# Head attention of one pair moved into the rotary attention of the next pass

**Trace summary.** How to read it: one execution, slowest core, us unless ns; L and a number is a source line. 1 busy time by engine, 2 the same in 40 slices (tenths; PEclk the granted TensorE clock), 3 DMA queues, 4 the chain that set the end, 5 groups by cost and what they waited for, 6 DMA issues and landing times. The chain is left out here.

```text
span 6568.0 us, 94244 instructions
## 1 busy us (share of the span) xinstructions
PE 4758.0 (72%) x36064; PEld 2835.9 (43%) x36064; DVE 3699.6 (56%) x10712; ACT 1783.1 (27%) x2547; POOL 1787.4 (27%) x2620
## 2 busy tenths in 40 slices
PE   5979797979788786958668478477487585674774
PEld 3444444454445453634334345335244343443453
DVE  3545454555555554645564764755665756647647
ACT  2333333323233332423123132041131131230310
POOL 2132222222222223433222321330331232223213
PEclk9788878989898887978768678687588587786886
DMA  4000000000000001730000000000000000000000
GB/s 147 1 21 1 21 1 21 1 21 4 18 7 15 11 11 45 226 106 15 0 17 10 0 22 5 2 25 0 8 19 0 14 14 0 19 9 0 24 4 3
DMA packets 140813, 146.44 MB, mean 22 GB/s; under 512 B 30958, under 2 KB 124848, under 8 KB 139848
## 3 DMA queue, kind: packets, MB, share of 16 engines
q1 hardware_dynamic: 113192, 93.50, 4.8%
q0 software_dynamic: 18432, 37.79, 1.9%
q10 hardware_dynamic: 8736, 8.91, 0.4%
HBM read 70.22 MB, written 61.51 MB: 20 GB/s over the span
## 5 line engine op out<-in xcount | busy, mean ns | idle before, releaser
L743 DVE CUSTOM_DVE_ANT_0 twin<-twin,w_mask_row 128x512 f32<-128x512 f32 (+3 forms) x2048 | 950.4, 522 | 575.5 <-PE twin L1624 569.1
L1642 PE MATMUL twin<-arena 32*128 32x128 f32 (+3 forms) x4096 | 782.2, 494 | 53.6 <-DVE arena L743 53.6
L1624 PE MATMUL twin<-arena 32*128 32x128 f32 (+3 forms) x4096 | 805.7, 530 | 21.1 <-DMA arena<-hres 14.2
L1343 ACT ACTIVATE arena<-twin 128x768 f32<-128x768 f32 (+1 forms) x544 | 478.3, 881 | 699.3 <-PE twin L1653 435.6
L1624 PEld LDWEIGHTS twin<-arena 32*128 32x128 f32 x4096 | 369.1, 213 | 435.1 <-issue 160.5
L1642 PEld LDWEIGHTS twin<-arena 32*128 32x128 f32 x4096 | 338.6, 193 | 232.1 <-issue 93.6
L659 POOL TENSOR_SCALAR ve<-mv 128x4 f32<-128x4 f32 x128 | 27.7, 216 | 1489.7 <-DVE mv L703 1489.2
L1577 PE MATMUL twin<-w_ident,b 128*128 128x128 f32 x320 | 86.1, 422 | 415.7 <-DVE b L724 415.7
L662 POOL TENSOR_SCALAR ve<-ssq 128x4 f32<-128x4 f32 x96 | 34.0, 354 | 1280.4 <-DVE ssq L1194 750.3
L583 POOL TENSOR_SCALAR_AFFINE_SELECT arena<-arena 128x256 f32<-128x256 f32 x352 | 153.0, 436 | 635.2 <-ACT arena L1343 634.9
L303 POOL DMA_INDIRECT sorted_x<-got,w_mo_first_slots x288 | 288.7, 1002 | 112.6 <-issue 86.5
(11 more groups left out here) (417 smaller groups left out, 10374.9 us busy)
## 6 DMA issues: line engine op xcount, KB each, us to landing
sorted_y<-arena SPq DMA_DIRECT2D x96, 256.0 KB, 2.8
sorted_x<-zeros ACTq DMA_DIRECT2D x2, 4096.0 KB, 20.0
a<-sorted_x SPq DMA_DIRECT2D x64, 128.0 KB
b<-sorted_x SPq DMA_DIRECT2D x64, 128.0 KB
hres<-sorted_x SPq DMA_DIRECT2D x64, 128.0 KB, 2.5
sorted_x<-got,w_mo_first_slots POOLq DMA_INDIRECT x288, 2.2
got<-sorted_y,back POOLq DMA_INDIRECT x288, 2.5
w_mo_wgu<-mo_wgu SPq DMA_DIRECT2D x1, 4096.0 KB
```

Of the source, the lines that this page charges most:

```text
L743: last = dve.tensor_tensor_reduce(s[:, e, at:at + w], s[:, e, at:at + w], W["mask_row"][:, T - w:T], -1.0, 3e38, ALU.add, ALU.min, into)
L1343: act.activation(at_pt[tag][n % len(at_pt[tag])][:, :, 0:w], twin[SLOT["scores_t", c, u] % 3][:, :, 0:w], ACT.Exp, scale=1.0 if tag == "l1 ...
L1624: last = pe.matmul(s[:, e, at:at + w], queries[r, P * i:P * (i + 1)], keys[r, 0:w], start=(at == 0), stop=True, skip_group_check=True)
L1642: last = pe.matmul(s[:, e, at:at + w], keys[r, P * m:P * (m + 1)], queries[r, P * m:T], start=(at == 0), stop=(tag == "l2"), skip_group_ch ...
```

**Timings so far.**

- time, median of 3 (lowest, highest): 6531.85 us (6524.68, 6552.43)
- the profiled execution: 6569.58 us, span 6568.0 us
- granted TensorE clock, mean: 0.806
- PE busy / DVE / ACT / POOL: 4758.0 us (72%) / 3699.6 us (56%) / 1783.1 us (27%) / 1787.4 us (27%)
- one pass of the second loop (layer norm of pass seven, 5659.6, to that of pass eight, 6117.3): 457.7 us

**Task.**

```python
def _rmsnorm(x, gamma):
    return gamma * x * jax.lax.rsqrt(jnp.mean(x * x, axis=-1, keepdims=True) + EPS)
...
def _L2_attn_ref(x, Wq, bq, Wk, bk, Wv, bv, Wo, bo):      # 16 heads of 8, tokens attend over tokens
    q, k, v = _rope(proj(Wq, bq), e), _rope(proj(Wk, bk), e), proj(Wv, bv)
    att = jnp.einsum('bhqd,bhkd->bhqk', q, k) / scale
    att = jax.nn.softmax(jnp.where(causal[None, None], att, -jnp.inf), axis=-1)
    y = jnp.einsum('bhqk,bhkd->bhqd', att, v)
    return y.transpose(0, 2, 1, 3).reshape(b, t, e) @ Wo + bo
...
def _L3_ffn_ref(x, ...):                                  # H = 16, HD = 8: within a token, heads attend over heads
    h = _rmsnorm(x, gamma1)
    q = (h @ Wq + bq).reshape(b, t, H, HD)
    k, v = jnp.split((((h @ Wdown + bdown) @ Wup + bup)).reshape(b, t, H, 2 * HD), 2, axis=-1)
    att = jnp.einsum('bthd,btgd->bthg', q, k) / np.sqrt(HD)
    out = jnp.einsum('bthg,btgd->bthd', jax.nn.softmax(att, axis=-1), v).reshape(b, t, D)
    x = x + (out @ Wo + bo)
    h2 = _rmsnorm(x, gamma2)
    gate = jax.nn.softmax(h2 @ Wg + bg, axis=-1)          # 8 experts
    return x + jnp.einsum('btd,edf,bte->btf', h2, We, gate)
...
x = x + _L2_attn_ref(_layernorm(x), ...)                  # rotary attention
x = x + _L2_ffn_ref(_layernorm(x), ...)                   # 8 experts, top 2
x = x + _L3_attn_ref(_layernorm(x), ...)                  # state-space layer
x = x + _L3_ffn_ref(_layernorm(x), ...)                   # head attention, then gated experts
```

**Modification.** The second loop now runs the rotary attention, the two layers behind it and only the front of layer eight (norm, query, key and value products) for one pair. The rest of layer eight for that pair follows in the next pass. All sixteen products of 2048 elements are Pool's, put between the masks of the rotary attention; DVE sums each in two halves at fixed steps of the attention; the softmax stands at fixed steps too. The output product, second norm, gate and experts (`finish`) follow the rotary attention. Tensors that wait over the pass boundary lie in weights that are no longer used. The pairs are shifted by one (pair 0 comes last), the first pass does the head part on unset data, and a third loop of one pass (`finish_alone`) does the head part of the last pair. The 32 row fetches move from the rotary attention into the state-space layer, in front of its last norm.

```diff
...
-PARTS = ((0, 4), (4, 8))
+PARTS = ((0, 4), (4, 8), (8, 9))
...
+        spent = W["mo_wgu"]
+        ht_q = [W["l0_wo4"], absorbed_q[:]]
+        ht_o = ht_q
+        ht_kv = [W["l0_cs_feat"].rearrange("p s (u c) -> p (s u) c", u=2),
+                 spent[:, 7168:8192].rearrange("p (t c) -> p t c", t=NT)]
+        ht_sc = [spent[:, 1024 * q:1024 * (q + 1)].rearrange("p (t h g) -> p t h g", t=NT, h=H) for q in PAIR]
+        ht_pr = [spent[:, 2048 * (i + 1):2048 * (i + 2)] for i in range(2)]
+        ht_sm = [spent[:, 6144 + 128 * q:6272 + 128 * q].rearrange("p (s c) -> p s c", s=2) for q in PAIR]
+        ht_norm = [spent[:, 6400 + 12 * q:6412 + 12 * q].rearrange("p (s t) -> p s t", s=3) for q in PAIR]
+        ht_f = [absorbed_o[:].rearrange("p g d -> p (g d)"), spent[:, 6424:6936]]
+        ht_x = [W["l0_w1"].rearrange("p (t d) -> p t d", t=NT), W["l0_w2"]]
+        ht_res = [W["l0_wk4"], W["l0_wq4"]]
...
-                            sp.dma_start(back[:].rearrange("p q c -> p (q c)"), returns[bass.ds(pair + 1, 1)].rearrange(
+                            sp.dma_start(back[:].rearrange("p q c -> p (q c)"), returns[bass.ds(pair + 2, 1)].rearrange(
...
-                        if last == LAYERS:
+                            sp.dma_start(dst, ht_x[q]).then_inc(sg["x_stored"], 16)
...
+                        def product(m):
+
+                            phase, q, t = m // (2 * NT), m // NT % 2, m % NT
+                            if m >= 2:
+                                pool.wait_ge(sg["f_read"], m - 1)
+                            kv = ht_kv[q][:, t]
+                            if phase == 0:
+                                pr = ht_pr[m % 2].rearrange("p (h g d) -> p h g d", h=H, g=H)
+                                left = ht_q[q][:, t].rearrange("p (h d) -> p h d", h=H).unsqueeze(2)
+                                right = kv[:, 0:D].rearrange("p (g d) -> p g d", g=H).unsqueeze(1)
+                                shape = [P, H, H, DH]
+                            else:
+                                pool.wait_ge(sg["f_exp"], q + 1)
+                                pr = ht_pr[m % 2].rearrange("p (h d g) -> p h d g", h=H, d=DH)
+                                left = ht_sc[q][:, t].unsqueeze(2)
+                                right = kv[:, D:2 * D].rearrange("p (g d) -> p d g", g=H).unsqueeze(1)
+                                shape = [P, H, DH, H]
+                            pool.tensor_tensor(pr, left.broadcast_to(shape), right.broadcast_to(shape),
+                                               ALU.mult).then_inc(sg["f_pool"], 1)
...
-                            pool.wait_ge(sg["m_back"], 16)
+
+                        def l2_masks():
                             for c in range(QUARTETS):
                                 for u in range(STEPS_OF):
                                     mask("l2", c, u)
-                                fetch_rows(pool, sg, range(HG * c, HG * (c + 1)))
...
+                                    if u == 1 and c < HEAD_QUARTETS:
+                                        product(4 + 2 * c)
+                                if c < HEAD_QUARTETS:
+                                    product(5 + 2 * c)
...
+                        if first == L2_ATTENTION:
+                            l2_clear()
+                            product(0)
+                            product(1)
+                        if first == LAYERS:
+                            for m in range(4 * NT):
+                                product(m)
+                            finish_norms()
...
-                        for layer in range(first, last):
+                        for layer in range(first, min(last, LAYERS)):
                             for of_layer, kind in enumerate(norms_of_layer[layer]):
-                                if (layer, of_layer) == (LAYERS - 1, 2):
-                                    head_products()
+                                if (layer, of_layer) == (LAYERS - 2, 2):
+                                    pool.wait_ge(sg["m_back"], 16)
+                                    fetch_rows(pool, sg, range(2 * SLOTS_OF_SEQ))
...
                             if layer == L2_ATTENTION:
-                                pool.wait_ge(sg["rstd_ready"], n)
+                                product(2)
+                                product(3)
                                 l2_masks()
+                            if layer == L2_ATTENTION + 1:
+                                finish_norms()
...
+                            for m in range(2):
+                                take(m, 0)
+                                take(m, 1)
...
+                            take(2, 0)
+                            take(2, 1)
 
                             def beside(c, u):
-                                pass
+                                if (c, u) in TAKE_STEP:
+                                    take(*TAKE_STEP[c, u])
+                                if (c, u) == (-1, 1):
+                                    head_maxima(0)
+                                if (c, u) == (0, 2):
+                                    head_sums(0)
+                                if (c, u) == (3, 1):
+                                    head_maxima(1)
+                                if (c, u) == (4, 1):
+                                    head_sums(1)
+                                if (c, u) == (5, 1):
+                                    head_outputs(0)
+                                if (c, u) == (7, 1):
+                                    head_outputs(1)
                             twin_attention("l2", beside)
...
+                            finish()
...
+                        def take(m, half):
+
+                            phase, q, t = m // (2 * NT), m // NT % 2, m % NT
+                            dve.wait_ge(sg["f_pool"], m + 1)
+                            heads = slice(H // 2 * half, H // 2 * (half + 1))
+                            if phase == 0:
+                                i = dve.tensor_reduce(ht_sc[q][:, t, heads], ht_pr[m % 2].rearrange(
+                                    "p (h g d) -> p h g d", h=H, g=H)[:, heads], AX, ALU.add)
+                            else:
+                                i = dve.tensor_reduce(ht_o[q][:, t].rearrange("p (h d) -> p h d", h=H)[:, heads],
+                                                      ht_pr[m % 2].rearrange("p (h d g) -> p h d g", h=H, d=DH)[:, heads],
+                                                      AX, ALU.add)
+                            if half == 1:
+                                i.then_inc(sg["f_read"], 1)
+
...
+                        def head_maxima(q):
+                            sc = ht_sc[q].rearrange("p t h g -> p (t h) g")
+                            red = ht_sm[q][:, 0]
+                            dve.wait_ge(sg["f_read"], NT * (q + 1))
+                            done(dve.tensor_reduce(red, sc, AX, ALU.max))
+                            dve.tensor_tensor(sc, sc, red.unsqueeze(2).broadcast_to([P, NT * H, H]),
+                                              ALU.subtract).then_inc(sg["f_sc"], 1)
+
+                        def head_sums(q):
+                            red = ht_sm[q][:, 1]
+                            dve.wait_ge(sg["f_exp"], q + 1)
+                            done(dve.tensor_reduce(red, ht_sc[q].rearrange("p t h g -> p (t h) g"), AX, ALU.add))
+                            done(dve.reciprocal(red, red))
+
+                        def head_outputs(q):
+                            o = ht_o[q].rearrange("p t (h d) -> p (t h) d", h=H)
+                            dve.wait_ge(sg["f_read"], 2 * NT + NT * (q + 1))
+                            dve.tensor_tensor(o, o, ht_sm[q][:, 1].unsqueeze(2).broadcast_to([P, NT * H, DH]),
+                                              ALU.mult).then_inc(sg["f_o"], 1)
+
...
                             def residual(q):
...
-                                done(dve.tensor_tensor(HR[q][:], HR[q][:], pb3(q, 1), ALU.add))
-                                rms_stats(q, HR[q][:], B[q][:])
-                                done(dve.tensor_tensor(X[q][:], X[q][:], HR[q][:], ALU.add))
+                                done(dve.tensor_tensor(ht_res[q], ht_res[q], pb3(q, 1), ALU.add))
+                                done(dve.tensor_tensor(B[q][:], ht_res[q], ht_res[q], ALU.mult))
+                                dve.tensor_reduce(ht_norm[q][:, 0], B[q][:], AX, ALU.add).then_inc(sg["f_ssq"], 1)
+                                done(dve.tensor_tensor(ht_x[q], ht_x[q], ht_res[q], ALU.add))
 
...
-                                    weigh_values(q, t)
-                                    if q == 1:
-                                        (residual, second_norm, gate, gate_weights)[t](0)
-                                o = ht_o[q].rearrange("p t (h d) -> p (t h) d", h=H)
-                                dve.tensor_tensor(o, o, red.unsqueeze(2).broadcast_to([P, NT * H, DH]),
```

(124 more changed lines are left out.)

106 lines of the change are left out of this document (32 added, 74 removed).

**Forecast.** It took head attention as DVE-bound and rotary attention as PE-bound with DVE slack. Net 116 - 50 - 25 - 2 = 39 us a pass, 312 us in eight, against 145 us extra pass: 167 us saved, 6365 us, 8 in 10 between 6270 and 6490.

**Outcome.** Slower: a run takes 0.77% more time than it did.

6584.66 us median of 16 runs (6569.23 to 6602.09), against 6528.06 us for the kernel before on the same chips: a ratio of 1.0077, 95% interval 1.0061 to 1.0093. The change costs about 57 us; the forecast was 6365 us.

The account below looks back on a forecast made before the run.

Parts of the forecast that it names:

- the growth of the attention: Rotary attention, each pass: sums and softmax put inside it, uneven load and slowed divisions lengthen it by 25 us.
- What is removed: Each pass of the second loop: everything from the head products to the last addition goes, about 116 us.
- 2 us: Each pass: a further 2 us subtracted in the net saving, with no reason given.
- What stands behind the attention: Behind the rotary attention: the part after the sums moves there, about 50 us a pass, overlapping with nothing.
- a division of 3.68 us beside a Pool product: DVE product of two SBUF tiles: 3.68 us beside a Pool product, against 0.69 us with a PSUM operand and Pool idle.
- a price of up to 3 us for each of eight divisions: DVE in the rotary attention: the eight divisions may lose up to 3 us each beside Pool products.
- The 47 us of sums and softmax: DVE in the rotary attention: 37 us of sums and about 10 us of softmax make 108 us in a 107 us stage.
- Pool should fit: Pool in the rotary attention: two products of 4.48 to 5.35 us fit each of six quartets of about 13 us.
- The extra pass: Added pass for the last pair: products 72 us, start and softmax some 20 us, finish about 50 us; 145 us.
- The rival named for the slower side: Rotary attention: Pool products hold masks back, DVE runs in series; growth 60 us, 6 us saved a pass, 6630 us; slower 0.15.

**Why the prediction was wrong.**

The main cause of the slower time, outright: the Pool products that the change puts beside the rotary attention and the pass's start read SBUF, and DVE operations with two SBUF operands stand still until the product beside them has ended (a division took 5.14 us for 0.69 us). Written as three memsets each, at least as long as the products, which read nothing (the head attention then works on constants), the products left a kernel of 6312.63 us, 272 us under the 6584.66 us of the change and 3.5% under the kernel before. The blocking is what turned a gain into a loss. The step of the forecast that failed by the most is its 25 us for the growth of the attention; it measured 48.3 us.

- **What is removed, 116 us a pass less 2 us: 103.9 us came.** The 116 us were read correctly, but they hid two things; the 2 us the forecast did not explain. About 8 us of the front of layer eight (the key and value products of the second sequence and their copies) had run beside the head products and now stands alone. And at the next start 7 us came back, where the first two products block the sixteen expert additions, 11.90 us for 4.66 us; the boundary between the passes itself got some 3 us shorter.
- **What stands behind the attention, 50 us: 44.6 us.** Right, slightly generous.
- **The growth of the attention, 25 us: 48.3 us.** This is the step that failed: 23 us a pass, 186 us in eight. The forecast had the mechanism, from a division of 3.68 us beside a Pool product, and even a price of up to 3 us for each of eight divisions. Those alone are 24 us, so its 25 us left next to nothing for the 47 us of added DVE work and nothing for PE behind a blocked DVE. The measured growth has three parts.
  - The divisions, 21 us on DVE. Five of the eight have a Pool product beside them and they meet it every time, because the product waits for the sum at step two and the division stands at step three. Such a division lasts as long as what is left of the product, here 4.2 to 5.2 us and not 3.68 us. The forecast's own example shows it too: it began 2.2 us into a product of 5.35 us and ended 0.54 us behind it, as the divisions do.
  - What came by way of PE, which waits behind the maxima, some 14 us. With two memsets in place of each product the attention was 35.6 us shorter, which is 14 us more than the divisions. In its middle part DVE was then 21.3 us less busy (85.45 instead of 106.72 us), nearly all of it the divisions, and the rest of the difference is time in which DVE stood idle. PE waited 20.1 us for maxima there after the change and 6.0 us before it; its mean granted clock, between the levels of 1.2 and 2.4 GHz, fell from 0.95 to 0.78. With the memsets the waits were 6.2 us and the granted clock 0.93, with the same sums on DVE.
  - What was left with these memsets, 13 us over the 143.7 us before, which is the next point.
- **The 47 us of sums and softmax as the bound: a minor part.** With all of this work on DVE and no blocking, the attention took 156.6 us on average with two memsets for each product and 160.4 us with three, 13 and 17 us over the 143.7 us before. So most of the slack of DVE beside a PE-bound attention was real. Half of the sums left out, with the blocking in place, gave back 76 us in all.
- **Pool should fit: right in the main.** Three memsets for each product kept Pool busy for 163.72 us a pass, against 159.65 us with the products, and left an attention of 156 to 163 us, where the products left 192 us. Going from two memsets to three cost some 8 us a pass, so masks and sums that come late have a price, but a small one. The row fetches cost 0.5 us where they are now.
- **The extra pass, 145 us: 143.0 us.** Right in the sum, by luck in its terms: the sixteen products took 79.7 us and not 72 us, because those for the values take 5.5 us, not 4.48 us, while the softmax and what stands before the finish took 14 us and not 20 us; the finish took 49.3 us. The pass is paid once, and with 10 us saved a pass instead of 39 us eight passes could not pay for it.
- **The rival named for the slower side** (products hold back the masks and DVE runs in series, 6630 us) had a growth of 60 us, nearer to the 48.3 us than the forecast, and in the main the wrong reason. Its sum leaves out the 2 us of the forecast: with them a pass saves 4 us, not 6 us, and the total is some 6645 us.

The Trainium skill, page "SBUF — State Buffer", section "Who interferes with whom", states the rule: a DVE instruction with two SBUF inputs contends with a GpSimd (Pool) instruction that reads SBUF, "not with one that only writes it". The traces agree: a division took 5.14 us beside a product and 0.69 us inside a memset. The same page of the Trainium skill, section "Summary: rules for kernel authors", says that the one of the two that is issued second is blocked until the first finishes. The division's end 0.54 us behind the product's end agrees. In "Who interferes with whom" the Trainium skill also lists tensor_scalar among the operations that can take the shared pair of ports, if its operands meet certain conditions. The layer norm's application, a tensor_scalar, took 9.43 us beside two products for 1.08 us without, which agrees.

Moving only the first product of each quartet behind its division, with all work kept, gave 6453.36 us, 131 us less than the change and 1.2% less than the kernel before. Its attention took 176.3 us on average; what of the 16 to 20 us between that and the attention with memsets belongs to the later masks and what to other meetings of the two engines stays open. A kernel in which no product meets a blocked operation, at the pass's start too, was not tried.

**What to carry to other kernels.**

Before element work is moved to Pool beside another stage, list the DVE operations of that stage by where their operands lie. Inside a Pool product, maxima with a PSUM operand took 0.60 us, as beside memsets, and sums of one SBUF tensor 1.22 us where they took 1.21 us without; operations with two SBUF operands took as long as the Pool instruction had left, and so did a tensor_scalar on one SBUF tensor. If a blocked operation stands at a fixed step next to the new Pool work, price it as meeting every time and for the whole rest of the Pool instruction, and add what the in-order queue behind it and PE lose. One wait that puts the Pool instruction behind the short DVE operation is a cheap remedy (131 us here), but see what it meets next: moved from the expert additions to the layer norm, two products made the kernel 51 us slower still.

**What the runs showed of the hardware that was not expected.**

- Four DVE operations of 128x128 with one SBUF tensor and two per-partition scalars took 9.43 us beside two Pool products, 1.08 us without.
- A Pool product of 128x2048 takes 4.44 us for the scores and 5.58 us for the values even in the extra pass, where four of each run one after another (17.75 and 22.33 us for four).
- An idle of 3.51 us on PE was followed by matmuls of 1.65 us for eight where a group of the same size before the idle took 0.92 us; the granted clock was 1.00 before the idle and 0.50 behind it. So on PE the block cost more than the idle that it shows.
- The block seems to go the other way too. In the kernel before, a Pool product that began while a DVE operation of two SBUF operands was still running (it ended at 6019.87) took 6.41 us, where the one ahead of it took 5.36 us:

```profile
6016.89 2.98 DVE L1234 TENSOR_TENSOR arena<-arena 128x1024 f32<-128x1024 f32 x1
```

```profile
6013.42 5.36 POOL L648 TENSOR_TENSOR arena<-arena 128x2048 f32<-128x2048 f32 x1 [2.71 <-DVE arena L1222]
6018.74 6.41 POOL L648 TENSOR_TENSOR ring<-arena 128x2048 f32<-128x2048 f32 x1
```
